# Routing inside the attention loop, and shared and routed experts in one block of units

### What is the reference?

```python
h = tok(x)                                   # (16, 256, 256)
h = h + attn(layernorm(h))                   # 16 heads of 16
x = layernorm(h)
# ffn(x), s tokens of d = 256, E = 16, K = 2
logits = x_tokens @ router_w + router_b
probs = softmax(logits)
vals, idx = top_k(probs, K)
vals = vals / (sum(vals) + 1e-09)
pos = (cumsum(one_hot(idx_flat)) * one_hot(idx_flat)).sum(axis=1) - 1
within = pos < C                             # C = ceil(1.25 * N * K / E)
expert_inputs[idx_flat, pos] += x_pair * within
expert_outputs = vmap(mlp)(expert_inputs, w_gate, w_up, w_down)
gathered = expert_outputs[idx_flat, pos] * (vals_flat * within)
out = h + x + mlp(x, sw_gate, sw_up, sw_down) + gathered.reshape(N, K, d).sum(axis=1)
```

### Which lines change?

1. `route` goes. Logits are made per chunk inside the loop of `attend`. Softmax, top two and slots are made there in five batches of chunks (0 to 3, 4 to 7, 8 to 11, 12 to 14, and 15), with the batch's steps put between the steps of the attention on each engine.
2. The inverse list is written to DRAM by indirect DMAs on GpSimd's queue, one for each tile and choice (64 in all), each with 128 entries of 4 bytes. A batch's DMAs stand together at the end of an iteration of GpSimd's loop.
3. `experts` is one block: shared units 0 and 1, the 16 experts, and then shared units 2 to 7. The list is read back during unit 0.
4. The high parts of the expert weights are made by ScalarE and the low parts by VectorE, where they were made by VectorE and GpSimd.
5. The expert rows are scattered to token order (80 indirect DMAs) and read back with 32 plain DMAs. The region that they go to is cleared during `make_tokens` with 8 MB of zeros.
6. The weights of the shared expert are loaded and split in the last iterations of `attend`. Tiles of the attention lie in the experts' buffers.

```diff
+            sp.wait_ge(zero_ready, 1)
+            pairs_v = y2_dram[0:2 * C * 256].rearrange("(k p n) d -> k p (n d)", k=4, p=P)
+            for k in range(4):
+                sp.dma_start(pairs_v[k].rearrange("p (a d) -> p a d", d=512),
+                             zero[:].unsqueeze(1).to_broadcast([P, 8, 512])).then_inc(cleared, 16)
...
             for b in range(2):
                 sp.wait_ge(stored[b], 64 * NG // 2)
+            sp.wait_ge(cleared, 64)
...
+    ROUTE = []
+    for w0 in range(0, C - 4, 4):
+        r = w0 + 6
+        ROUTE.append(((w0, w0 + 4), dict(a=(r, 4), b=(r, 6), c=(r + 1, 0), d=(r + 1, 2), e=(r + 1, 4), sum=(r + 2, 3),
+                                         f=(r + 2, 5), g=(r + 2, 6), h=(r + 2, 7))))
+    ROUTE.append(((C - 4, C - 1), dict(a=(C + 1, 4), b=(C + 1, 5), c=(C + 1, 5), d=(C + 1, 6), e=(C + 1, 6),
+                                       sum=(C + 1, 7), f=(C + 1, 7), g=(C + 1, 7), h=(C + 2, 0))))
+    ROUTE.append(((C - 1, C), dict(a=(C + 2, 3), b=(C + 2, 3), c=(C + 2, 4), d=(C + 2, 4), e=(C + 2, 5),
+                                   sum=(C + 2, 5), f=(C + 2, 6), g=(C + 2, 6), h=(C + 2, 7))))
+    REST = (C - 4) // 4
...
+                if c == LOOPS[0] + 3:
+                    sp.wait_ge(r_const, 4)
+                    sp.dma_start(router.pairs[0:E * CAP].rearrange("(e p s) o -> p e (s o)", e=E, p=P),
+                                 no_pair.rearrange("p (e s) -> p e s", e=E).bitcast(U32)).then_inc(list_set, 16)
+                if c == C - 1:
+                    sp.wait_ge(stk[0][0], stacked(C - 2))
+                    sp.wait_ge(stk[0][1], stacked(C - 2))
+                    shared_w.load(sp, E, 0, sw_loaded)
...
+                for k, (_, at) in enumerate(ROUTE):
+                    if at["g"][0] == c:
+                        t0, t1, nt = route_tiles(k)
+                        pool.wait_ge(slot_ready, k + 1)
+                        pool.wait_ge(r_const, 10)
+                        pool.wait_ge(list_set, 16)
+                        for t in range(t0, t1):
+                            for m in range(2):
+                                nc.gpsimd.indirect_dma_start(
+                                    router.pairs, bass.IndirectOffsetOnAxis(ap=slot_of[:, m, t:t + 1], axis=0),
+                                    pair_id[:, m, t:t + 1].bitcast(U32), None).then_inc(router.listed, 16)
             pool.wait_ge(r_done, C)
...
+                    if i == 2 and real(u - 1):
+                        w = u - 1
+                        act.wait_ge(lg_ps, w + 1)
+                        k = next(k for k, (ws, _) in enumerate(ROUTE) if ws[0] <= w < ws[1])
+                        at = QT * (w - ROUTE[k][0][0])
+                        if k >= 2:
+                            act.wait_ge(shifted, k - 1)
+                        A_(lg[:, k % 2, at:at + QT].rearrange("p t e -> p (t e)"), psum[Z][:, S:S + QT * E],
+                           ACT.Copy).then_inc(lg_ready, 1)
...
+            def route_a(k):
+                t0, t1, nt = route_tiles(k)
+                dve.wait_ge(lg_ready, ROUTE[k][0][1])
+                if k == 0:
+                    dve.wait_ge(r_loaded, 32)
+                    dve.wait_ge(r_const, 10)
+                logits = lg[:, k % 2, 0:nt]
+                link(TT(logits, logits, rb[:].unsqueeze(1).to_broadcast([P, nt, E]), ALU.add))
+                link(RED(s_a[:, 0:nt], logits, AX.X, ALU.max))
+                TT(work[:, 0:nt], logits, wide(s_a[:, 0:nt], nt), ALU.subtract).then_inc(shifted, 1)
+            def route_b(k):
+                t0, t1, nt = route_tiles(k)
+                dve.wait_ge(exp_done, k + 1)
+                if k == 0:
+                    dve.wait_ge(list_set, 16)
+                link(RED(s_b[:, 0:nt], ex[:, 0:nt], AX.X, ALU.add))
+                link(nc.vector.reciprocal(s_a[:, 0:nt], s_b[:, 0:nt]))
+                link(TT(prob[:, 0:nt], ex[:, 0:nt], wide(s_a[:, 0:nt], nt), ALU.mult))
...
+            def choose(k, m):
+                t0, t1, nt = route_tiles(k)
+                p, w, e = prob[:, 0:nt], work[:, 0:nt], em[:, 0:nt]
+                link(RED(best[:, m, 0:nt], p, AX.X, ALU.max))
+                link(TT(w, p, wide(best[:, m, 0:nt], nt), ALU.is_equal))
+                link(TT(w, w, e, ALU.mult))
+                link(RED(idx[:, m, 0:nt], w, AX.X, ALU.min))
+                link(TT(hot[:, m, 0:nt], e, wide(idx[:, m, 0:nt], nt), ALU.is_equal))
+                if m == 0:
+                    link(STT(out=p, in0=hot[:, 0, 0:nt], scalar=-4.0, in1=p, op0=ALU.mult, op1=ALU.add))
+            def route_e(k):
+                t0, t1, nt = route_tiles(k)
+                if k:
+                    dve.wait_ge(sum_ps, k)
+                    ch.tick(nc.vector.tensor_copy(run[:, 0], run[:, route_tiles(k - 1)[2]].bitcast(F32)))
+                link(TT(both[:, 0:nt], hot[:, 0, 0:nt], hot[:, 1, 0:nt], ALU.add))
+                for j in range(nt):
+                    last = TT(run[:, j + 1], run[:, j].bitcast(F32), both[:, j].bitcast(F32), ALU.add)
+                    link(last)
+                dve.nop().then_inc(hot_ready, 1)
...
+            def route_f(k):
+                t0, t1, nt = route_tiles(k)
+                dve.wait_ge(pos_ready, k + 1)
+                for m in range(2):
+                    link(TT(work[:, 0:nt], hot[:, m, 0:nt], pos[:, 0:nt], ALU.mult))
+                    link(RED(place[:, m, 0:nt], work[:, 0:nt], AX.X, ALU.add))
+            def route_g(k):
+                t0, t1, nt = route_tiles(k)
+                f, s, x = fits[:, :, 0:nt], slot_f[:, :, 0:nt], spare[:, :, 0:nt]
+                link(TS(f, place[:, :, 0:nt], float(CAP), None, ALU.is_lt))
+                ch.tick(STT(out=x, in0=f, scalar=1.0, in1=neg_pair[:, :, t0:t1], op0=ALU.subtract, op1=ALU.mult))
+                link(STT(out=s, in0=idx[:, :, 0:nt], scalar=float(CAP), in1=place[:, :, 0:nt], op0=ALU.mult, op1=ALU.add))
+                link(TT(s, s, f, ALU.mult))
+                link(TT(s, s, x, ALU.add))
+                TS(slot_of[:, :, t0:t1], s, float(E * CAP), None, ALU.add).then_inc(slot_ready, 1)
...
+            def sums(k, bank):
+                t0, t1, nt = route_tiles(k)
+                pe.wait_ge(hot_ready, k + 1)
+                mm(bank[:, 0:nt * E], before_r[:], both[:, 0:nt].rearrange("p t e -> p (t e)"), start=True, stop=False)
+                mm(bank[:, 0:nt * E], ones_r[:], run[:, 0:nt].rearrange("p t e -> p (t e)"), start=False,
+                   stop=True).then_inc(sum_ps, 1)
...
+                        w = u - 1
+                        if real(w):
+                            pe.wait_ge(yt_ready, w + 1)
+                            need(pe, on_ready, min(2 * t, 2 * C))
+                            if w == 0:
+                                pe.wait_ge(r_loaded, 32)
+                            for q in range(QT):
+                                last = product(psum[Z][:, S + q * E:S + (q + 1) * E],
+                                               [(y_t[:, dt, QT * P * w + q * P:QT * P * w + (q + 1) * P], rw[:, dt])
+                                                for dt in range(DT)])
+                            last.then_inc(lg_ps, 1)
...
-def route(nc, router_w, router_b, ident, psum, y_t, slots, slot_of, gate, weights, CAP):
...
+    UNITS = ([("s", n) for n in range(FIRST)] + [("e", n) for n in range(E)]
+             + [("s", n) for n in range(FIRST, T // 4)])
...
+    TURN = {6: {3: (0, 1), 5: (2,)}, 3: {1: (0, 1), 2: (2,)}}
+    LAST = unit_of(E - 1)
...
+            for i in range(NU + 1):
+                if i < NU:
+                    gate_up(i)
+                if i:
+                    down(i - 1)
...
+            def gate_up_high(n):
+                i = unit_of(n)
+                act.wait_ge(w_in[n % 2], 64 * (n // 2 + 1))
+                if n >= 2:
+                    act.wait_ge(gu_ps, GU[i - 1])
+                whole, high, _ = weights.pieces((n + 1) % 2, *weights.expert(n))[0]
+                A_(high, whole, ACT.Copy).then_inc(gw_hi, 1)
+            def down_high(n):
+                if n >= 2:
+                    act.wait_ge(d_ps, DN[unit_of(n) - 1])
+                for whole, high, _ in weights.pieces((n + 1) % 2, *weights.expert(n))[1:]:
+                    A_(high, whole, ACT.Copy).then_inc(dw_hi, 1)
...
+            def gate_up_low(n):
+                dve.wait_ge(gw_hi, n + 1)
+                whole, high, low = weights.pieces((n + 1) % 2, *weights.expert(n))[0]
+                TT(low, whole, high.bitcast(F32), ALU.subtract).then_inc(gw_lo, 1)
+            def down_low(n):
+                for k, (whole, high, low) in enumerate(weights.pieces((n + 1) % 2, *weights.expert(n))[1:]):
+                    dve.wait_ge(dw_hi, 2 * n + k + 1)
+                    TT(low, whole, high.bitcast(F32), ALU.subtract).then_inc(dw_lo, 1)
...
+                        if i == 0 and j == 1:
+                            dve.wait_ge(list_in, 16)
```

(114 more changed lines are left out.)

899 lines of the change are left out of this document (382 added, 517 removed).

### Where does the old version spend its time?

The page is one execution under the profiler, slowest core; times in us unless marked ns, Lnnn a source line. Parts: engine busy times, 40 slices in busy tenths (PEclk is TensorE's granted clock), DMA queues, the critical chain, the costliest instruction groups (busy, mean ns, idle before and its releaser), DMA issues. The chain is left out here.

```text
span 995.0 us, 19302 instructions
## 1 busy us (share of the span) xinstructions
PE 808.2 (81%) x7080; PEld 685.2 (69%) x7080; DVE 659.1 (66%) x1179; ACT 408.7 (41%) x838; POOL 493.6 (50%) x573
## 2 busy tenths in 40 slices
PE   3255368999999999989462479899899899889997
PEld 2255256777777777755311379899899899868886
DVE  6999326688888888782249555655655655627777
ACT  4211112667766766766120033443443443424331
POOL 1999343344554545233403654655655655247762
PEclk9566777899999999999685579999999999989999
DMA  4012477577566667730110134335335445023442
GB/s 143 17 50 66 133 157 87 84 97 103 80 106 109 89 95 102 107 47 24 60 50 0 32 92 139 110 113 165 109 111 166 109 110 166 27 90 117 132 128 95
DMA packets 95337, 94.89 MB, mean 95 GB/s; under 512 B 25182, under 2 KB 90398, under 8 KB 95264
## 3 DMA queue, kind: packets, MB, share of 16 engines
q1 hardware_dynamic: 88352, 75.02, 35.6%
q0 software_dynamic: 6912, 18.88, 7.1%
HBM read 45.01 MB, written 23.07 MB: 68 GB/s over the span
## 5 line engine op out<-in xcount | busy, mean ns | idle before, releaser
L829 DVE TENSOR_REDUCE mx<-bank 128x2 f32<-128x512 f32 x256 | 164.7, 685 | 55.6 <-PE bank L891 55.1
L1390 PE MATMUL bank<-xt,egu 128*128 128x320 f32 (+1 forms) x1152 | 187.2, 317 | 4.2 <-DVE xt L1510 3.0
L1390 PEld LDWEIGHTS bank<-xt,egu 128*128 128x128 f32 (+1 forms) x1152 | 172.8, 184 | 5.1 <-issue 3.6
L761 ACT ACTIVATE pr<-bank 128x512 f32<-128x512 f32 x256 | 139.6, 597 | 37.8 <-PE bank L895 37.7
L1475 ACT ACTIVATE sg<-bank 128x320 f32<-128x320 f32 (+3 forms) x120 | 56.1, 468 | 196.5 <-PE bank L1390 196.5
L1543 DVE TENSOR_TENSOR hf<-bank,sg 128x320 f32<-128x320 f32 (+3 forms) x120 | 63.4, 528 | 107.9 <-ACT sg L1475 104.9
L1531 DVE TENSOR_TENSOR hid<-hf,hid 128x320 fp32r<-128x320 f32 (+3 forms) x120 | 106.0, 884 | 0.5
L891 PE MATMUL bank<-ks,qs 48*128 48x256 f32 x512 | 100.0, 313 | 7.8 <-DVE mx L829 7.2
L895 PE MATMUL bank<-qs,ks 50*128 50x256 f32 x512 | 98.5, 309 | 2.0 <-ACT pr L761 2.0
L891 PEld LDWEIGHTS bank<-ks,qs 48*128 48x128 f32 x512 | 71.3, 191 | 33.0 <-issue 17.7
L1597 POOL DMA_INDIRECT xg<-y_scratch,slots x80 | 80.3, 1004 | 27.0 <-issue 21.0
(11 more groups left out here) (205 smaller groups left out, 1480.5 us busy)
## 6 DMA issues: line engine op xcount, KB each, us to landing
qs<-qk SPq DMA_DIRECT2D x96, 128.0 KB, 4.0
ks<-qk SPq DMA_DIRECT2D x96, 128.0 KB, 5.2
expert_rows_scratch<-yb SPq DMA_DIRECT2D x16, 640.0 KB, 3.3
raw<-in_L_ffn_w_gate_dram SPq DMA_DIRECT2D x16, 352.0 KB, 3.3
raw<-in_L_ffn_w_up_dram SPq DMA_DIRECT2D x16, 352.0 KB, 3.8
h_scratch<-h_out SPq DMA_DIRECT2D x32, 128.0 KB, 2.5
y_scratch<-y SPq DMA_DIRECT2D x16, 256.0 KB, 2.8
raw<-in_L_ffn_w_down_dram SPq DMA_DIRECT2D x16, 256.0 KB, 3.9
```

The source lines that it names most:

```text
L761: A_(pr[:, 2 * (i % 4) + k].rearrange("p t s -> p (t s)"), psum[S2B + k], ACT.Exp, scale=SCALE).then_inc(p_ready, 1)
L829: nc.vector.tensor_reduce(mx[:, :, 2 * j + k], psum[S1B + k].rearrange("p (t s) -> p t s", t=QT), AX.X, ALU.max).then_inc(s1_max, 1)
L1390: last = mm(psum[bank + k][0:FW[f], 0:cw], gu_w(b, l, dt, g, f), x_view(b, r)[:, dt, c0:c0 + cw], start=(m == 0), stop=(m == 3 * DT - 1))
```

### What were the times without the change?

| what | value |
|---|---|
| time, median of 3 runs | 994.2 us (993.58 to 996.05) |
| the profiled execution, its span | 996.79 us, 995.0 us |
| PE, DVE, ACT, POOL busy | 808.2, 659.1, 408.7, 493.6 us |
| mean granted TensorE clock | 0.897 |
| ACT starts the last copy to `y_t` (end of attention) | 490.40 us |
| PE starts the first logits product of `route` | 494.54 us |
| PE transposes the last y | 489.25 us, 4 instructions, 1.11 us |
| POOL starts a chunk's y in two iterations in a row | 391.92 and 411.34 us, 19.4 us apart |

### Did it help?

The edit cost 2.7% of the run time.

The changed kernel takes 1022.2 us (median of 4 runs, 1020.2 to 1022.8) against 994.5 us for the kernel before (median of 4 runs; the 994.2 us above leave one of them out): a ratio of 1.0274, 95% interval 1.0254 to 1.0293. It is slower by 28 us. The span of its profiled execution is 1018.3 us, 23.3 us more than before.

A forecast was written before the change was run, and what follows sets the result against it. Bounds: TensorE in attention and experts, VectorE's chain in routing. 994 - 18 (earlier start of units) - 17 (expert waits) + 3 (combining) + 3 (zeros) = 965 us; likeliest 960, range 932 to 984.

The forecast's parts named there:

- routing stage between attention and experts removed: Between the last copy of y (490.4 us) and the first expert product (about 576 us): some 85 us removed.
- logits products on TensorE: Inside the attention loop: 64 added products on a full TensorE cost 10 to 18 us, say 11.
- routing steps leaking into the loop: Attention loop: VectorE, idle 58 of 230 us, gets some 30 us of short instructions; 4 us leak through.
- two runs of scatters in the loop: Attention loop: GpSimd issues 16 scatters in about 18 us ahead of the next maxima; two batches stall TensorE some 10 us each.
- the last chunk's y held back: End of the attention loop: the third batch of scatters delays the last chunk's y by 12 us.
- tail after the last y: End of attention: the last batch's chain takes some 12 us, then four scatters and a restart 8 us.
- expert stage: Experts: waits on the low part of x (18.8 us) and phase barrier (4.6 us) mostly go; 17 us gained, 3 us paid.
- clearing 8 MB with zeros: Token stage: the zeros should fit in its emptier transfers; given 3 us.
- the stalls might be smaller: GpSimd stalls in attention: may well be smaller than priced, so the likeliest is 960 us, below the sum of 965.
- The denser combining at the end: End of the expert stage: denser combining costs 3 us.
- The way to slower that was named: Three scatter runs pass in full to TensorE (25 us more), zeros delay stores of h by 20 us: about 1005 us; slower 0.06.

### Why was the prediction wrong?

The forecast was 960 us (932 to 984), faster with 0.92; 1022.2 us was measured. The main cause of the slowdown is the 64 list scatters, issued on GpSimd in four runs of sixteen (the last run is two batches, 12 and 4): without them (and so without a list, with as many expert rows moved) the changed kernel took 968.3 us instead of 1022.2, so they cost 54 us. Of that 38.5 us lie in the attention loop and 18.2 us in the tail behind it, and the stages before and behind differ by 3 us the other way. The routing steps put between those of the attention cost another 37 us: without both it took 931.0 us. With all its scatters and steps, and only the first two runs cut into four parts each, the changed kernel took 994.5 us, as long as the kernel before (995.5 us in the same set of runs).

Term by term, with what the runs measured:

| term of the sum, us | forecast | measured |
|---|---|---|
| routing stage between attention and experts removed | -85 | -86.1 |
| logits products on TensorE | +11 | +11.8, with all else that is new in the loop |
| routing steps leaking into the loop | +4 | about +16 for two batches |
| two runs of scatters in the loop | +20 | +30 |
| the last chunk's y held back | +12 | +16.7: 6.4 go without the scatters, 10.3 more without the steps |
| tail after the last y | +20 | +32.8 |
| expert stage | -14 | -3.3 |
| clearing 8 MB with zeros | +3 | -0.3 |

The single terms leave some 6 us of the span's 23.3: they lie in the intervals beside those that were priced, 2 us with the scatters and 4 us with the steps. (Of the 2 us, 1.5 lie ahead of the first scatter, where the changed kernel's granted clock was lower than in the run without them; that difference is open.) From the sum of these terms, 965 us, the forecast took 5 us off because the stalls might be smaller; they were larger.

**The stall by scatters was seen, and its size was not.** The forecast said that a run of sixteen issues stands before the next chunk's maxima in GpSimd's order, and priced two stalls at 10 us. They were 16.6 and 13.3 us, taken as the difference of one interval with and without scatters (37.4 against 20.8 us, 31.3 against 18.0); the waits alone were 14.1 and 11.0 us. Two parts were missing. An issue takes 1.26 us from start to start (0.96 us busy and 0.30 us between), so a run takes 20.2 us and not 18. And after its wait of 14.05 us TensorE worked at a mean granted clock of 0.67 for 8.5 us. The run that added only such scatters to the kernel before stalled TensorE by up to 13.5 us, which shows that no routing is needed for it.

The GPSIMD Engine Reference of the Trainium skill says, in "When to use GPSIMD", that cores of GpSimd generate the descriptors of a DMA issued through it. The trace agrees in so far as each issue here occupies the engine for 0.96 us, and it shows that this time stands in line with the engine's arithmetic; that descriptors are what fills it no run here shows.

**The step that failed outright is VectorE's.** "VectorE has 58 us idle in 230 and gets some 30 us of short instructions: 4 us leak through" spread the new work evenly over the loop. No row gave the 4 us. The change packs about forty short instructions of a batch, most of them 0.3 us and some 1.0 us long, into some three iterations, each of which has 5 us of VectorE's idle time (58 of 230, on 19.4). Over 15 us of such a batch, in the kernel without scatters, VectorE was busy 14.2 us and TensorE 10.7; without the steps VectorE was busy 12.1 us and TensorE all of it. The steps of ScalarE and TensorE were left out together with VectorE's, so its part was not measured alone. The steps cost 8 us a batch in the loop, and all of them together 37 us: 968.3 against 931.0 us with and without them.

**The last chunk's y had two delays, and the forecast had one.** It put 12 us on the third run of scatters. In the changed kernel that run did come last, but without scatters the interval up to this copy was still 19.4 us, against 25.8 with them and 9.1 without the steps too. Behind it stood the routing of chunks 12 to 14: ScalarE's list copies the places of that batch before the last y, which waited, transposed, for 7.2 us in the kernel without scatters. VectorE's chain for these places is crossed there by 4.6 us of splitting the shared expert's weights.

**The tail was summed from its arithmetic, and its issues were left out.** It was put at 12 us of chain and 8 us for four scatters and a restart. The chain was right: 12 us after the last copy to `y_t` it was done, at 582 us. But GpSimd still had the twelve issues of the batch before in its list ahead of the last four: it issued without pause from 573.0 to 593.0 us, and the next block began at 600.6. Without scatters the next block began 0.5 us after the routing was done. The tail, 32.8 us, was 14.6 us without scatters and 5.5 us without the steps too.

**In the expert stage one wait was exchanged for others.** The forecast let the waits of TensorE on the low part of x go and counted them, with the 4.6 us at the barrier between the phases, as 17 us of gain. The barrier's wait went and the others did shrink, from up to 1.3 us to 0.3 us each. But the low parts of the weights are now made on VectorE, by subtractions of 1.63 us where copies of 0.89 us stood, and TensorE waits for hf instead, 6.6 us in all where it was 1.2. (hf is VectorE's product of gate and up in an expert's hidden layer. No run moved the subtractions back, so that they cause this wait is argued and not shown.) An expert unit takes 18.2 us instead of 18.6, which is 6 us for sixteen. Some of that is lost at the first expert, whose rows are late: TensorE is busy 4.8 us of 10 from 620 to 630 us. The denser combining at the end cost about the 3 us that it was given: TensorE waits 4.7 us for `h_tok` where it waited 1.1.

The GPSIMD Engine Reference of the Trainium skill says in "Key points" that GpSimd shares its SBUF interfaces with VectorE, with contention where VectorE has two inputs in SBUF. The trace agrees: VectorE's subtraction for the low part of hid, which reads two tiles in SBUF, took 1157 ns on average (128x320) in the kernel before, where GpSimd split weights beside it; most took 480 ns, and one took 3.18 us, from 863.06 us, beside a split of GpSimd from 862.66 to 865.88 us. In the changed kernel, where GpSimd only issues DMAs, they took 480 ns. That VectorE became faster by this was right; that TensorE would gain all of it was not.

The rest held in its size: the stage removed (in which TensorE waited for GpSimd, 21.3 us, more than for VectorE, 11.0 us, though the forecast hung it on VectorE alone), the logits, and the zeros, which cost no time that can be told from the spread (with them the loop started at 226.5 to 229.5 us in four kernels, without them at 226.8 and 230.5). With the logits luck helped: the forecast counted 64 products, and the trace has 128 instructions, eight a chunk in 0.96 us.

The way to slower that was named (25 us more by all runs of scatters passing on in full, 20 us by the zeros holding back the stores) is not what happened. The zeros cost nothing. In the loop the scatters cost 38.5 us where 32 were forecast; the larger misses were the routing steps (37 us in loop and tail where 4 and a chain of 12 were forecast), the issues left over in the tail, and the gain that the expert stage did not give.

### What carries over to other kernels?

Work moved into a busy loop is priced at the iterations where it lands, per engine and in order, and not against the idle time of the whole loop: here 40 short VectorE instructions and a 20 us run of DMA issues met iterations of 19.4 us. An indirect DMA of 128 entries took GpSimd about 1.3 us here, start to start, for 4 bytes an entry as for 1 KB; when the engine also feeds the critical path, the issues go in small groups, at most as long as the engine's idle time before the next result that others wait for (cutting two runs of sixteen into fours brought 28 us back). Once a stage is taken away, what is issued last in the loop before it becomes the new tail: count the issues still in the queue, not the arithmetic alone.

### What did the runs show of the hardware?

- An indirect DMA of 128 entries took GpSimd the same time for 4-byte entries (a median of 0.96 us) as for rows of 1 KB scattered (0.96 us) or gathered in the kernel before (0.95 us), with 0.30 us between two in a row. The gathers of the same rows took a median of 1.09 us in the changed kernel; why is open.
- After a stop of TensorE of 14.05 us the granted clock had fallen to 0.50 (1.2 GHz), and the 8.5 us after it had a mean of 0.67. With the stops of at most 1.7 us that the kernel without list scatters has from 305 to 345 us it stayed at 1.00. But the changed kernel, which has issued no scatter by then, had stops of at most 1.7 us there too, and its clock was 0.66 from 315 to 320 us and 0.74 from 330 to 335 us. The interval between two copies to `y_t` there was 27.2 us against 25.7. What makes the two differ is open.
